# A gated 3x3 convolution: the first pair's conv taken from its own rows, and pieces of VectorE's work per pair given to ScalarE and GpSimd

## The chip, the core and the metric

The kernel runs on one core of a Trainium2 chip. The metric is the device time of one execution, in microseconds. A profile of one execution shows what each engine did: TensorE (PE, with PEld for its weight loads), VectorE (DVE), ScalarE (ACT), GpSimd (POOL) and SyncE (SP), which issues most of the DMA.

## The reference

Eight images of 256 channels and 64 x 64 pixels. Each is group normalised (32 groups of 8 channels), then a convolution with a gate per channel, tap and pixel is added to it:

```
xg = group_norm(x)
yc = relu(w_c1 @ xg + b_c1)          # 64 channels, 1x1
c  = w_c2 @ yc + b_c2                # 256 channels
yd = relu(conv3x3(xg, w_d1) + b_d1)  # 64 channels
d  = w_d2 @ yd + b_d2                # 9 taps
attn = 1 + tanh(d[tap] + c[channel])
out = x + sum over channel n and tap k of W[o, n, k] * patches[n, k] * attn[n, k]
```

## The kernel before

**Tiling.** The 256 channels are H = 2 halves of 128 partitions. An image is cut into four pairs (q = 0 to 3) of two blocks of 8 rows, so a block is 512 pixels. A pair takes 18 steps (e = 0 to 17), nine taps for each of its two blocks. Pairs are counted through all images by p (32 in all), steps by g.

**Numbers in two parts.** Nearly every value that TensorE multiplies is kept as a high and a low part in 16 bits, and a product is three matmuls: high by high, high by low, low by high. A high part is a ScalarE copy, a low part a subtraction (value minus high part), on VectorE or GpSimd.

**A step.** TensorE makes the scores `sc` of step g+4 (`scores`, L983; LEAD = 4), ScalarE takes their tanh into `t` (`tanh`, L545), VectorE makes the gated patch `u` from `t` (in PSUM the scores, in SBUF t and the rows) in `gate` (L825), ScalarE its high part `uh` (`high`, L553), VectorE its low part `ul` (`low`, L840), and TensorE adds 24 matmuls to `acc` (`outputs`, L1030). There is one buffer of `sc` and of `t`: the scores of g+1 wait for the tanh of g, the tanh of g+1 waits for the gate of g. There are two of `u`, four of `uh` and `ul`. Each engine's program is in a fixed order, and the constants at L59 to L78 say in which step of a pair a piece of other work stands.

**Other work of a pair, one pair ahead (or two).** The 3x3 conv of the 64 channels works on sums and differences of rows, the four windows of `row_window` (L361), each with a high part (`rows_high`, L559) and a low part (`row_window_low`, L368); GpSimd makes windows and low parts two pairs ahead in `split_rows` (L443), in half pieces, each of which waits for the `low` of a step (16 pieces a pair, and four quarters of `x_low` in q = 1). `conv_slots` (L1059) is 72 matmuls, half at e = 0 and half at e = 5. Its second result goes through `m12` (`keep_m12`, `m12_rest`) and `row_sums` (L1076). `channel_slots` (L1084) is the 1x1 conv from `xch` and `xcl`, `hidden_d` and `hidden_c` (L573, L579) are the two relus, `yd_rest` and `yc_rest` their low parts, `tap_products` (L1097) gives the taps' biases `dsb` (`tap_bias`, L585). VectorE cuts these in three 16-bit parts with four operations (`split_taps`, L808), one in each of the steps 12 to 15. SyncE swaps halves of `yc` with a DMA (`swap`, L325), and the first scores of a pair wait for that swap and for `dpart`.

**Once an image** there are statistics of the next one (`stats`, in q = 1), the group mean and variance over TensorE, and the reciprocal root on GpSimd (`root`, L430) with Newton's step on VectorE (`group_root`, L758). Into step 2 of three pairs in four and step 9 of q = 0 falls a `normalise` (L770).

**Ahead of the first step** all this is done for pair 0 in one chain: maxima of the weights and their scales, statistics, root, normalisation, windows and their parts on VectorE and ScalarE, conv, m12, row sums, relus, taps' biases. GpSimd and ScalarE scale and split the weights of the small convs. Sixteen warm-up matmuls (L1131) wait for `gnewton`. The weights `W` of the output are only split in the steps 1 to 9 of pair 0 (`weights_high`, `weights_low`); their maximum is `weight_max(4)` (L675), their scale `weight_scale(4, 1)`.

## Time and profile before

| | before |
|---|---|
| median of 3 runs | 2106.9 us (2106.86 to 2107.58) |
| the profiled execution | 2105.9 us |
| its span, from the first to the last instruction | 2104.1 us |
| mean granted TensorE clock | 0.994 |
| busy: PE, DVE, ACT, POOL | 97%, 89%, 75%, 35% |

The span is a little shorter than the execution's own time, which holds what lies around it. A busy share is a mean over the span. The clock of 1 is TensorE's higher level of 2.4 GHz, 0.5 the lower one of 1.2 GHz. A name such as L842 is a line of the kernel. In a timeline the columns are start, duration, engine, line, operation, the tiles written and read, their shape, and how many instructions of one kind stand in a row; brackets tell how long the engine stood idle and what released it.

### The profile page before, as it was taken

The numbers are of one execution on the slowest core, as the hardware profiler recorded it, in microseconds if no ns is written. First come the engines' busy times: TensorE is split into PE (matmuls) and PEld (weight loads), VectorE is DVE, ScalarE is ACT, GpSimd is POOL, SyncE is SP. The second block draws the span as 40 slices with busy tenths as digits, with TensorE's granted clock in tenths as the row PEclk, the third lists the DMA queues.
The fourth block names the chain that finished last, engine by engine and source line by source line (L and its number), as shares of the span: only waits on it lengthen the run. The fifth ranks groups of instructions, "written<-read, shape, count | busy, mean of one in ns | idle before, by whom it ended". The sixth has DMA issues, their size and how long they took to land.

```text
span 2104.1 us, 44720 instructions
## 1 busy us (share of the span) xinstructions
PE 2049.2 (97%) x18212; PEld 874.5 (42%) x18212; DVE 1863.6 (89%) x1918; ACT 1588.2 (75%) x2130; POOL 735.4 (35%) x551
## 2 busy tenths in 40 slices
PE   3799999999999999999999999999999999999999
PEld 1344444444444444444444444444444444444444
DVE  7999888998899888998889988899888998888887
ACT  3777878777777778777777777877777777777776
POOL 4543333433333333433334333343333334333200
PEclk9899999999999999999999999999999999999999
DMA  4131012110031110311112111130111301111101
GB/s 156 30 121 32 20 46 110 57 46 26 26 125 42 47 46 7 125 41 46 46 46 86 46 41 46 46 108 25 45 43 46 126 12 40 41 46 46 46 6 61
DMA packets 33035, 115.82 MB, mean 55 GB/s; under 512 B 3008, under 2 KB 3648, under 8 KB 32576
## 3 DMA queue, kind: packets, MB, share of 16 engines
q1 hardware_dynamic: 32400, 112.83, 15.3%
q8 instruction: 145, 2.38, 0.5%
q14 instruction: 58, 0.48, 0.1%
q10 hardware_dynamic: 432, 0.14, 0.0%
HBM read 71.01 MB, written 33.55 MB: 50 GB/s over the span
## 4 chain that ended last, share of the span: by engine, by line
PE 81%; DVE 14%; issue 2%; ACT 2%; POOL 0%; DMA 0%; SPq 0%; DVEq 0%; ACTq 0%; POOLq 0%
PE acc L1050 56%; PE yp L1069 12%; PE sc L1003 5%; DVE u L834 5%; DVE ul L842 4%; PE yp L1090 2%; PE sc L999 2%; ACT t L550 2%; DVE dhi L819 2%; PE yp L1050 1%; PE yp L1101 1%; DVE dsb L815 0%; PE yp L1080 0%; DVE bnst L733 0%; PE acc L1022 0%
## 5 line engine op out<-in xcount | busy, mean ns | idle before, releaser
L550 ACT ACTIVATE t<-sc,vec 128x512 f32<-128x512 f32 x1152 | 713.9, 659 | 446.3 <-PE sc L1003 280.7
L834 DVE SCALAR_TENSOR_TENSOR u<-t,xn 128x1024 f32<-128x1024 f32 x576 | 703.1, 1221 | 203.2 <-ACT t L550 202.2
L1050 PE MATMUL acc<-uh,wh 64*128 64x512 f16 (+1 forms) x4504 | 861.1, 377 | 0.2 <-DVE osb L854 0.2
L1050 PE MATMUL acc<-uh,wl 64*128 64x512 f16 (+1 forms) x4504 | 855.0, 374 | 0.0
L1050 PE MATMUL acc<-ul,wh 64*128 64x512 f16 (+1 forms) x4504 | 855.0, 374 | 0.0
L842 DVE TENSOR_TENSOR ul<-u,uh 128x1024 f16<-128x1024 f32 x576 | 713.8, 1239 | 7.8 <-ACT uh L557 7.8
L557 ACT ACTIVATE uh<-u 128x1024 f16<-128x1024 f32 x576 | 609.4, 1058 | 0.4 <-DVE u L834 0.4
L365 POOL TENSOR_TENSOR xt<-xn 128x528 f32<-128x528 f32 (+1 forms) x244 | 329.6, 1351 | 676.2 <-DVE ul L842 481.7
L370 POOL TENSOR_TENSOR xtl<-xt,xth 128x528 f16<-128x528 f32 (+1 forms) x244 | 353.2, 1447 | 493.6 <-DVE ul L842 478.2
L1050 PEld LDWEIGHTS acc<-uh,wh 64*128 64x128 f16 x4504 | 222.7, 94 | 383.8 <-PE acc L1050 143.1
L1050 PEld LDWEIGHTS acc<-uh,wl 64*128 64x128 f16 x4504 | 224.0, 94 | 257.8 <-issue 0.6
L1050 PEld LDWEIGHTS acc<-ul,wh 64*128 64x128 f16 x4504 | 224.5, 94 | 192.5 <-issue 0.4
L1003 PE MATMUL sc<-dpart,dsel 64*128 64x512 bf16 x1152 | 221.2, 377 | 11.4 <-ACT t L550 8.3
L1069 PE MATMUL yp<-xth,wdh 128*64 128x512 f16 x768 | 151.9, 392 | 3.1 <-DVE xtl L370 3.1
L1069 PE MATMUL yp<-xtl,wdh 128*64 128x512 f16 x768 | 150.2, 387 | 0.0
L1069 PE MATMUL yp<-xth,wdl 128*64 128x512 f16 x768 | 150.0, 387 | 0.0
L561 ACT ACTIVATE xth<-xt 128x1056 f16<-128x1056 f32 x128 | 135.8, 1080 | 11.7 <-DVE xt L365 11.0
L1003 PEld LDWEIGHTS sc<-dpart,dsel 64*128 64x128 bf16 x1152 | 59.0, 94 | 95.4 <-ACT t L550 35.8
L854 DVE SCALAR_TENSOR_TENSOR osb<-acc,wdescale,osb 128x512 f32<-128x512 f32 x126 | 88.7, 745 | 10.2 <-PE acc L1050 4.8
L733 DVE BATCH_NORM_STATS2 bnst<-xraw 128x6 f32<-128x512 f32 x128 | 82.5, 680 | 0.2 <-DMA xraw<-in_x_dram 0.2
L790 DVE TENSOR_TENSOR xcl<-xn,xch 128x1024 f16<-128x1024 f32 x50 | 80.6, 1654 | 0.0
L1069 PEld LDWEIGHTS yp<-xth,wdh 128*64 128x64 f16 x768 | 43.1, 108 | 66.3 <-issue 30.8
(124 smaller groups left out, 975.7 us busy)
## 6 DMA issues: line engine op xcount, KB each, us to landing
xraw<-in_x_dram SPq DMA_DIRECT2D x32, 1024.0 KB, 8.8
osb<-in_x_dram SPq DMA_DIRECT2D x32, 1024.0 KB, 5.0
out_dram<-osb SPq DMA_DIRECT2D x31, 1024.0 KB, 4.0
yc<-yc SPq DMA_DIRECT2D x64, 128.0 KB, 2.3
wstage<-in_w_out_dram SPq DMA_DIRECT2D x1, 1280.0 KB, 14.9
osb<-in_w_out_dram SPq DMA_DIRECT2D x1, 1024.0 KB, 16.9
out_dram<-osb SPq DMA_DIRECT2D x2, 512.0 KB, 2.8
uh<-in_w_d_dram SPq DMA_DIRECT2D x1, 576.0 KB, 3.9
```

The costliest lines, as they stand in the source:

```text
L365: return eng.tensor_tensor(xt[:, c % XT_SLOTS, part], flat(rows_of(q, first))[:, part], flat(rows_of(q, second))[:, part], op)
L370: return eng.tensor_tensor(flat(xtl[:, q % 2, w])[:, part], xt[:, c % XT_SLOTS, part], flat(xth[:, q % 2, w])[:, part], ALU.subtract)
L550: nc.scalar.activation(t[:, :, h, :], sc[:, h, :].rearrange("p (r c) -> p r c", c=COLS), ACT.Tanh, bias=vec[:, 2 + h:3 + h]).then_inc(t_do ...
L557: nc.scalar.activation(flat(uh[:, l % 4]), u[:, l % 2], ACT.Copy).then_inc(hi_done, 1)
L561: nc.scalar.activation(flat(xth[:, q % 2, WINDOWS[c]]), xt[:, c % XT_SLOTS], ACT.Copy).then_inc(xth_done, 1)
L733: ins = nc.vector.bn_stats(bnst[:, h, n, :], xraw[:, h, 512 * n:512 * n + 512])
L834: nc.vector.scalar_tensor_tensor(out=u[:, l % 2].rearrange("p (r c) -> p r c", c=COLS), in0=t[:].rearrange("p r h c -> p (r h) c"), scalar ...
L842: nc.vector.tensor_tensor(flat(ul[:, l % 4]), u[:, l % 2], flat(uh[:, l % 4]), ALU.subtract).then_inc(lo_done, 1)
L854: nc.vector.scalar_tensor_tensor(out=rows, in0=sum_of(2 * p + b)[:, m, :].rearrange("p (r c) -> p r c", c=COLS), scalar=wdescale[:, 4:5], ...
L1003: nc.tensor.matmul(sc[:, h, :], dsel[rows, b, k, :], dpart[rows, q % 2, :], start=False, stop=True, skip_group_check=True).then_inc(s_done, 1)
L1050: ins = nc.tensor.matmul(sum_of(n)[:, m, :].rearrange("p (r c) -> p r c", c=COLS)[:, rows], w[part, k, h, m * P:(m + 1) * P], v[part, l % ...
L1069: ins = nc.tensor.matmul(yp[M * half:M * half + M, 0 if pair[0] == 0 else 1, :], (wdh, wdh, wdl)[j][:, c, h, k, :], (xth, xtl, xth)[j][:, ...
```

## The change

Five things are changed.

1. Pair 0 has no windows. `x0h` and `x0l` are the high and low part of its rows (18 rows, each half of channels by itself; `xn_halves` counts the halves of the normalisation), and `conv_rows` does its conv directly from them with all nine taps: 108 matmuls in place of 72, without `m12` and `row_sums`. The channel matmuls of pair 0 read the same rows. The middle row of taps has its weights in the place of tap 8 of `wh` and `wl`, which isn't filled before.
2. The weights' small preparations are spread anew: GpSimd keeps those that the conv of pair 0 needs, VectorE takes `wcl`, the low parts of `w2` and two of the windows' taps. The warm-up matmuls no longer wait for `gnewton`. The maximum of `W` and its scale are done ahead of the first step; the matmul that spreads the maximum stands ahead of the channel matmuls of pair 0. The parts of `W` start at step 0.
3. In every pair ScalarE writes the taps' biases twice, in float32 and as their first bf16 part; `split_taps` has three operations, in steps 12 to 14.
4. In every pair GpSimd does `yc_rest`, in the slot of step 14 of `split_rows`; that makes 17 pieces a pair, 21 in q = 1. VectorE still does it for pair 0.
5. Slots and steps are moved: GpSimd's pieces start at steps 3, 2, 5 and 4 for q = 0 to 3 (before: 3, 0, 3, 3), `rows_high` and `stats` have new steps, the root stands at step 2 of q = 2 among the pieces. Pair 1's windows 0 and 1 are made by VectorE, 2 and 3 by GpSimd ahead of the loop, with low parts in halves, one in each of the steps 1 to 4.

```diff
+FIRST_PIECES_AT = 1
+LATE = 2
 DRAIN_AT = 2
 NORMALISE_AT, NORMALISE_LAST_AT = 2, 9
-STATS = {0: 1, 1: 1, 2: 3, 3: 1, 4: 1, 6: 1, 7: 1, 8: 1, 9: 6}
+STATS = {2: 4, 3: 1, 4: 1, 5: 1, 6: 1, 7: 1, 8: 1, 9: 6}
 CHAN_AT, DEV_AT, EPS_AT, ROOT_AT = 10, 16, 1, 2
 X_HIGH_AT, X_LOW_AT = 3, 9
-ROWS_HIGH_AT = (6, 9, 9, 15)
+ROWS_HIGH_AT = ((6, 9, 9, 15), (6, 9, 12, 17), (7, 11, 11, 16), (6, 10, 10, 15))
 WINDOWS = (0, 3, 1, 2)
 M12_AT, HIDDEN_D_AT, TAP_BIAS_AT, HIDDEN_C_AT = 9, 11, 12, 12
-YD_REST_AT, YC_REST_AT = 11, 14
-SPLIT_TAPS_AT = (12, 13, 14, 15)
+YD_REST_AT = 11
+YC_REST_AT = 14
+SPLIT_TAPS_AT = (12, 13, 14)
 CONV_AT = 5
 ROW_SUMS_AT, TAP_PRODUCTS_AT, CHANNEL_AT = 7, 9, 9
 MEAN_AT, VAR_AT = 12, 16
-ROWS_AT = 3
-ROWS_STATS_AT, X_LOW_AFTER = 0, 5
-ROWS_HIGH_STATS_AT = (6, 9, 10, 15)
+ROWS_AT = (3, 2, 5, 4)
+X_LOW_AFTER = 5
 XT_SLOTS = 3
...
+        x0h, x0l = rows_part(xth), rows_part(xtl)
+        wd1h = wh[:, TAPS - 1].rearrange("p h m -> p (h m)")[:, 0:nR]
+        wd1l = wl[:, TAPS - 1].rearrange("p h m -> p (h m)")[:, 0:nR]
...
+            wd1 = wd1l.rearrange("p (h k) -> p h k", h=H)
+            wd1_high = wd1h.rearrange("p (h k) -> p h k", h=H)
+            pool.wait_ge(combined, 2)
             pool.wait_ge(wscale_done, 1)
             pool.wait_ge(wd_high, 1)
             taps_scaled(0)
-            taps_scaled(3).then_inc(wd_scaled, 1)
-            pool.wait_ge(w_loaded[1], 16)
-            pool.wait_ge(wd_high, 2)
-            weights_scaled(wf_c1, wscale[:, 1:2]).then_inc(wd_scaled, 1)
+            taps_scaled(3)
+            weights_scaled(g[:, 1], wscale[:, 0:1]).then_inc(wd_scaled, 1)
             pool.wait_ge(wd_scaled, 1)
             taps_low(0)
-            taps_low(3).then_inc(wd_low, 1)
-            pool.wait_ge(combined, 2)
-            pool.wait_ge(wd_high, 3)
-            taps_scaled(1)
-            taps_scaled(2).then_inc(wd_scaled, 1)
-            pool.wait_ge(w2_loaded, 2 * 16)
-            pool.wait_ge(hscale_done, 1)
-            pool.wait_ge(w2_high, 1)
-            for n in range(2):
-                ins = weights_scaled(w2raw[n], wscale[:, 2 + n:3 + n])
-            ins.then_inc(wd_scaled, 1)
+            taps_low(3)
+            nc.gpsimd.tensor_tensor(wd1, g[:, 1], wd1_high, ALU.subtract).then_inc(wd_low, 1)
...
                 def at_gate():
+                    if (g + steps[0]) % STEPS == YC_REST_AT:
+                        pool.wait_ge(yc_high, p)
+                        pool.wait_ge(lo_done, g + steps[0] - 1 + LO0)
+                        yc_rest(nc.gpsimd, p - 1)
+                        steps[0] += 1
                     if x_low_of is not None and steps[0] == X_LOW_AFTER:
                         for quarter in range(4):
                             pool.wait_ge(lo_done, g + steps[0] - 1 + LO0)
                             x_low_quarter(x_low_of, x_low_of % PAIRS, quarter // 2, quarter % 2)
                             steps[0] += 1
+                    if root_of is not None and g + steps[0] == IMG * (root_of - 1) + ROOT_GATE:
+                        root(root_of)
                     pool.wait_ge(lo_done, g + steps[0] - 1 + LO0)
                     steps[0] += 1
...
+                if root_of is not None and g + steps[0] <= IMG * (root_of - 1) + ROOT_GATE:
+                    root(root_of)
...
-            def second_low(c):
+            pool.wait_ge(xtl_done, WIN + 2)
+            for c in (2, 3):
+                row_window(nc.gpsimd, 1, c, WHOLE).then_inc(xt_done, 1)
+            for c in (2, 3):
                 pool.wait_ge(xt_done, WIN + c + 1)
                 pool.wait_ge(xth_done, WIN + c + 1)
-                row_window_low(nc.gpsimd, 1, c, WHOLE).then_inc(xtl_done, 1)
-            second_low(0)
-            pool.wait_ge(dpart_done, 1)
-            second_low(1)
-            row_window(nc.gpsimd, 1, 2, WHOLE).then_inc(xt_done, 1)
-            pool.wait_ge(xtl_done, WIN + 1)
-            row_window(nc.gpsimd, 1, 3, WHOLE).then_inc(xt_done, 1)
-            second_low(2)
-            second_low(3)
+                for n, part in enumerate(PARTS):
+                    pool.wait_ge(lo_done, FIRST_PIECES_AT + 2 * (c - 2) + n - 1 + LO0)
+                    ins = row_window_low(nc.gpsimd, 1, c, part)
+                ins.then_inc(xtl_done, 1)
...
+                at = g + ROWS_AT[q] + (LATE if i == 0 and q == 0 else 0)
                 if q == 1 and i < B - 1:
-                    split_rows(PAIRS * i + q + 2, (q + 2) % PAIRS, g + ROWS_STATS_AT, PAIRS * i + q + 1)
+                    split_rows(PAIRS * i + q + 2, (q + 2) % PAIRS, at, PAIRS * i + q + 1, i + 1)
                 else:
-                    split_rows(PAIRS * i + q + 2, (q + 2) % PAIRS, g + ROWS_AT)
+                    split_rows(PAIRS * i + q + 2, (q + 2) % PAIRS, at)
             for i in range(B - 1):
                 ahead(i, 0)
                 ahead(i, 1)
-                root(i + 1)
                 ahead(i, 2)
                 ahead(i, 3)
             ahead(B - 1, 0)
             ahead(B - 1, 1)
+            pool.wait_ge(yc_high, PAIRS * B)
+            yc_rest(nc.gpsimd, PAIRS * B - 1)
...
-                nc.scalar.activation(dsb[:], yp[:, 0, :], ACT.Identity, bias=vec[:, 4:5]).then_inc(dsb_done, 1)
+                for out in (dsb[:], dhi[:, 0]):
+                    ins = nc.scalar.activation(out, yp[:, 0, :], ACT.Identity, bias=vec[:, 4:5])
+                ins.then_inc(dsb_done, 1)
...
+            nc.scalar.activation(wd1h.rearrange("p (h k) -> p h k", h=H), g[:, 1], ACT.Copy, scale=wscale[:, 0:1])
...
-            for c in range(WIN):
-                rows_high(0, 0, c)
-            x_high(0, 0, 0)
-            x_high(0, 0, 1)
-            keep_m12(0)
+            for h in range(H):
+                act.wait_ge(xn_halves, h + 1)
+                nc.scalar.activation(x0h[:, :, :, h], xn[:, :, 0:BR + 1, h], ACT.Copy).then_inc(xth_done, WIN // H)
             rows_high(1, 1, 0)
+            rows_high(1, 1, 1)
+            act.wait_ge(wd_low, 2)
             hidden_d(0)
             hidden_c(0)
-            rows_high(1, 1, 1)
             tap_bias(0)
+            rows_high(1, 1, 2)
+            rows_high(1, 1, 3)
...
-                if p == 0 and e == 1:
+                if p == 0 and e == 0:
                     act.wait_ge(wscale_done, 2)
                     act.wait_ge(w_loaded[2], 2 * 16)
-                if p == 0 and 1 <= e <= TAPS:
-                    weights_high(e - 1)
-                if p == 0 and e in (1, 3):
-                    rows_high(1, 1, 2 if e == 1 else 3)
+                    weights_high(0)
+                if p == 0 and e + 1 < TAPS:
+                    weights_high(e + 1)
                 if not (last and q >= PAIRS - 2):
                     for c in range(WIN):
-                        if e == (ROWS_HIGH_STATS_AT if q == 1 and not last else ROWS_HIGH_AT)[c]:
+                        if e == ROWS_HIGH_AT[q][c] + (LATE if p == 0 else 0):
                             rows_high(p + 2, (q + 2) % PAIRS, c)
...
-                maxima = sc[:, 0] if first == 0 else yp[:, 1]
+                maxima = sc[:, 0] if first == 0 else acc[:, 0]
...
+                    if p == 0 and h == 1:
+                        ins.then_inc(xn_halves, 1)
...
+                ins.then_inc(xn_halves if p == 0 else xn_done, 1)
...
                     dve.wait_ge(dsb_done, p + 1)
-                    nc.vector.tensor_copy(dhi[:, 0], dsb[:]).then_inc(dstep, 1)
-                if part == 1:
-                    dve.wait_ge(dstep, 3 * p + 1)
                     nc.vector.scalar_tensor_tensor(out=dsb[:], in0=dhi[:, 0], scalar=vec[:, 6:7], in1=dsb[:],
                                                    op0=ALU.mult, op1=ALU.add).then_inc(dstep, 1)
+                if part == 1:
+                    dve.wait_ge(dstep, 2 * p + 1)
+                    nc.vector.tensor_copy(dhi[:, 1], dsb[:]).then_inc(dstep, 1)
                 if part == 2:
-                    dve.wait_ge(dstep, 3 * p + 2)
-                    nc.vector.tensor_copy(dhi[:, 1], dsb[:]).then_inc(dstep, 1)
-                if part == 3:
-                    dve.wait_ge(dstep, 3 * p + 3)
+                    dve.wait_ge(dstep, 2 * p + 2)
                     nc.vector.scalar_tensor_tensor(out=dpart[:, q % 2], in0=dhi[:, 1], scalar=vec[:, 7:8], in1=dsb[:],
                                                    op0=ALU.mult, op1=ALU.add).then_inc(dpart_done, 1)
...
             group_dev(0)
+            dve.wait_ge(wd_high, 2)
+            nc.vector.scalar_tensor_tensor(out=wcl[:].rearrange("p h m -> p (h m)"), in0=wf_c1, scalar=wscale[:, 1:2],
+                                           in1=wch[:].rearrange("p h m -> p (h m)"), op0=ALU.mult, op1=ALU.subtract)
             group_eps(0)
+            dve.wait_ge(hscale_done, 1)
+            dve.wait_ge(w2_high, 1)
+            for n in range(2):
+                ins = nc.vector.scalar_tensor_tensor(out=w2[n][:, 1], in0=w2raw[n], scalar=wscale[:, 2 + n:3 + n],
+                                                     in1=w2[n][:, 0], op0=ALU.mult, op1=ALU.subtract)
+            ins.then_inc(w2_low, 1)
+            dve.wait_ge(wd_high, 3)
+            taps_low(1)
             group_root(0)
...
+            for h in range(H):
+                dve.wait_ge(xn_halves, h + 1)
+                dve.wait_ge(xth_done, WIN // H * (h + 1))
+                nc.vector.tensor_tensor(x0l[:, :, :, h], xn[:, :, 0:BR + 1, h], x0h[:, :, :, h],
+                                        ALU.subtract).then_inc(xtl_done, WIN // H)
+            dve.sem_inc(xn_done, 1)
+            taps_low(2).then_inc(wd_low, 1)
             normalise(0, 1, 1)
-            x_low(0, 0, 0)
-            x_low(0, 0, 1)
-            m12_rest(0)
+            dve.wait_ge(xn_done, 2)
+            for c in (0, 1):
+                row_window(nc.vector, 1, c, WHOLE).then_inc(xt_done, 1)
+            for c in (0, 1):
+                dve.wait_ge(xt_done, WIN + c + 1)
+                dve.wait_ge(xth_done, WIN + c + 1)
+                row_window_low(nc.vector, 1, c, WHOLE).then_inc(xtl_done, 1)
+            weight_max(4)
             yd_rest(0)
-            yc_rest(0)
-            weight_max(4)
             weight_diagonal(diag_w, 4).then_inc(wmax_done, 1)
-            dve.wait_ge(norm_loaded, 3 * 16)
+            dve.wait_ge(yc_high, 1)
+            yc_rest(nc.vector, 0)
+            for part in range(3):
+                split_taps(0, 0, part)
+            dve.wait_ge(wred_done, 2)
+            weight_scale(4, 1)
+            dve.wait_ge(wscale_done, 2)
...
-                if p == 0 and e == 0:
-                    dve.wait_ge(wred_done, 2)
-                    weight_scale(4, 1)
-                    dve.wait_ge(wscale_done, 2)
-                if p == 0 and 1 <= e <= TAPS:
-                    weights_low(e - 1)
+                if p == 0 and e < TAPS:
+                    weights_low(e)
...
                 if not (last and q == PAIRS - 1):
-                    if e == YC_REST_AT:
-                        yc_rest(p + 1)
...
+            def conv_rows():
+                wd1 = [w.rearrange("p (h k m) -> p h k m", h=H, k=3) for w in (wd1h, wd1l)]
+                for h in range(H):
+                    for j, k in [(j, k) for k in range(TAPS) for j in (0, 2)] + [(1, k) for k in range(TAPS)]:
+                        if j == 1 and k == 0:
+                            pe.wait_ge(xtl_done, WIN // H * (h + 1))
+                        elif j == 0 and k == 0:
+                            pe.wait_ge(xth_done, WIN // H * (h + 1))
+                        for half in range(2):
+                            ky = (k // 3 + half) % 3
+                            w = (wdh, wdh, wdl)[j][:, WIN - 1 if ky == 2 else 0, h] if ky != 1 else wd1[j // 2][:, h]
+                            r = half + ky
+                            ins = nc.tensor.matmul(
+                                yp[M * half:M * half + M, 0, :], w[:, k % 3],
+                                (x0h, x0l, x0h)[j][:, r % 2, r // 2:r // 2 + BR, h, k % 3:k % 3 + COLS],
+                                start=(h == 0 and j == 0 and k == 0), stop=(h == H - 1 and j == 1 and k == TAPS - 1))
+                ins.then_inc(rows_summed, 1)
...
-            pe.wait_ge(gnewton, 4)
             warm_w = wdh[:, 0].rearrange("p h k m -> p (h k m)")
             for n in range(WARM):
                 nc.tensor.matmul(sc[:, 0, 0:warm_w.shape[1]], warm_w[:, 0:P], warm_w, start=True, stop=True)
             pe.wait_ge(wd_low, 1)
-            conv_slots(0, 0, 0, len(slots) // 2)
-            pe.wait_ge(wd_low, 2)
-            conv_slots(0, 0, len(slots) // 2, len(slots) // 2)
+            conv_rows()
+            pe.wait_ge(wmax_done, 2)
+            nc.tensor.matmul(acc[:, 0, 0:P], ones, diag_w, start=True, stop=True).then_inc(wred_done, 1)
             pe.wait_ge(c_loaded, 2 * 16)
             pe.wait_ge(w2_low, 1)
-            row_sums(0)
             channel_slots(0, 0)
             channel_slots(0, 1)
             tap_products(0)
@@ -1147,9 +1187,8 @@
             for g in range(1, LEAD):
                 scores(g, g, 0)
                 if g == 1:
-                    pe.wait_ge(wmax_done, 2)
-                    nc.tensor.matmul(yp[:, 1, 0:P], ones, diag_w, start=True, stop=True).then_inc(wred_done, 1)
                     pe.wait_ge(dsb_done, 1)
+                    pe.wait_ge(wd_low, 2)
```

## Rows read from the trace of the kernel before

**Rows 1.** The page, part 1: busy us of each engine, share, instructions.
```profile
PE 2049.2 (97%) x18212; PEld 874.5 (42%) x18212; DVE 1863.6 (89%) x1918; ACT 1588.2 (75%) x2130; POOL 735.4 (35%) x551
```

**Rows 2.** Busy time in three stretches ahead of pair 1: PE, PEld, DVE, ACT, POOL, clock.
```profile
56.18:71.18 15.00, 10.17 (x52) 3.52 (x53) 13.78 (x15) 8.08 (x12) 9.37 (x4) 0.61 0.01 1
71.18:136.81 65.63, 61.66 (x537) 26.81 (x537) 63.53 (x64) 53.89 (x75) 33.36 (x20) 0.97 0.24 86
...
78.20:81.65 3.45, 3.45 (x22) 1.61 (x19) 3.45 (x3) 1.70 (x4) 2.61 (x2) 0.51 0.02 5
```

**Rows 3.** The same view, one stretch for each of four pairs (q = 1, 2, 3, 0).
```profile
136.81:201.71 64.90, 64.55 (x576) 27.11 (x577) 60.74 (x70) 50.10 (x68) 22.49 (x18) 1.00 0.11 37
201.71:265.67 63.96, 63.81 (x571) 26.98 (x573) 55.57 (x57) 49.52 (x68) 22.12 (x16) 1.00 0.11 38
265.67:328.68 63.01, 62.87 (x572) 26.98 (x573) 54.12 (x51) 48.53 (x65) 22.11 (x16) 1.00 0.12 39
328.68:391.88 63.20, 63.06 (x571) 27.44 (x573) 57.98 (x58) 49.03 (x67) 26.05 (x19) 1.00 0.29 105
```

**Rows 4.** The chain of waits, 264 to 300 us: start, us, what.
```profile
271.43 2.61 PE acc L1050 x24
...
286.22 4.13 PE yp L1069 x36
```

**Rows 5.** Timeline of PE, 251.3 to 252.2 us: start, us, engine, line, operation.
```profile
251.40 0.38 PE L1050 MATMUL acc<-uh,wl 64*128 64x512 f16 x2
251.93 0.39 PE L1003 MATMUL sc<-dpart,dsel 64*128 64x512 bf16 x2
```

**Rows 6.** Timeline of DVE, 244 to 255 us.
```profile
247.30 0.69 DVE L806 TENSOR_TENSOR yc<-wstage,yc 128x512 f16<-128x512 f32 x1
247.90 1.42 DVE L819 CAST dhi<-dsb 128x512 bf16<-128x512 f32 x1
```

**Rows 7.** Line 819: durations in ns, min/median/max.
```profile
L819 DVE CAST dhi<-dsb x32: 420/1415/1419, 54.8 to 2032.6; 128x512 bf16<-128x512 f32 x32
```

**Rows 8.** Timeline of DVE, around 129 us and around 190 us.
```profile
126.92 1.22 DVE L842 TENSOR_TENSOR ul<-u,uh 128x1024 f16<-128x1024 f32 x1
...
129.61 2.31 DVE L842 TENSOR_TENSOR ul<-u,uh 128x1024 f16<-128x1024 f32 x1
...
189.72 1.18 DVE L748 TENSOR_TENSOR gdev<-chan,gmean 128x2 f32<-128x2 f32 x1
```

**Rows 9.** Timeline of all engines ahead of the first step.
```profile
27.54 0.82 DVE L777 TENSOR_SCALAR xn<-xraw,gmean,rstd 128x1024 f32<-128x1024 f32 x1 [0.52 <-DVE rstd L768]
...
34.61 0.64 PE L1069 MATMUL yp<-xth,wdh 128*64 128x512 f16 x2 [3.09 <-DVE xtl L370]
...
45.68 0.38 PE L1080 MATMUL yp<-m,rmix 128*128 128x512 f16 x1 [1.57 <-DVE m L797]
...
56.18 1.47 PE L999 MATMUL sc<-yc,wc 64*128 64x512 f16 x6 [4.67 <-DVE dpart L822]
...
58.08 1.24 ACT L550 ACTIVATE t<-sc,vec 128x512 f32<-128x512 f32 x2 [5.84 <-PE sc L1003]
...
58.26 2.42 DVE L683 TENSOR_TENSOR wmax<-wpart 128x1 f32<-128x1 f32 x1
...
63.03 1.21 DVE L834 SCALAR_TENSOR_TENSOR u<-t,xn 128x1024 f32<-128x1024 f32 x1
```

**Rows 10.** Groups of instructions, 26 to 50 us: busy us, mean ns, idle before.
```profile
L561 ACT ACTIVATE xth<-xt 128x1056 f16<-128x1056 f32 x6 | 6.5, 1082 | 11.7 <-DVE xt L365 11.0 <-POOL xt L365 0.6
...
L370 DVE TENSOR_TENSOR xtl<-xt,xth 128x1056 f16<-128x1056 f32 x4 | 4.9, 1256 | 0.1
```

**Rows 11.** Timeline of ACT, 237 to 241 us; in brackets idle before, and the releaser.
```profile
237.72 0.69 ACT L587 ACTIVATE dsb<-yp,vec 128x512 f32<-128x512 f32 x1
239.11 0.78 ACT L582 ACTIVATE wstage<-yp,hbias,hscale 128x512 f32<-128x512 f32 x1 [0.71 <-PE yp L1090]
```

**Rows 12.** Tile xcl: durations in ns, min/median/max.
```profile
L438 POOL TENSOR_TENSOR xcl<-xn,xch x28: 1120/1127/1137, 146.4 to 1685.7; 128x512 f16<-128x512 f32 x28
```

61 lines of the change are left out of this document (22 added, 39 removed).

## The prediction

> **What bounds the kernel now.** Read first the busy shares: TensorE is busy for 97% of the span, VectorE for 89%, ScalarE for 75%, GpSimd for 35% [rows 1]. That is an average, so the stages come next. Before the first output matmul at 71.18 us there is one serial chain; the last 15 us of it ran at a mean granted clock of 0.61. The first pair then takes 65.63 us, with TensorE busy for 61.66 us of it [rows 2]. Four later pairs take 64.90, 63.96, 63.01 and 63.20 us, with TensorE busy for all but 0.35 us or less of each [rows 3]. The chain of waits there is almost only TensorE: 24 output matmuls take 2.61 us and 36 conv matmuls 4.13 us [rows 4]; with the two score matmuls, one distance of 0.22 us more, a step takes 2.83 us. So VectorE's 89% is no bound of its own: relief pays only where TensorE stands still for it.
>
> Where does it? Look at starts of matmuls, not at busy time: from 251.40 us, the last pair of output matmuls, to the scores at 251.93 us there are 0.53 us, where the usual distance is 0.22 us [rows 5]. After the first pair I find 38 such places, where two lines of TensorE follow each other by over 0.34 us; beyond the usual 0.22 us they hold 12.0 us. This is the ceiling of all relief in the 31 pairs behind the first. Most lie in steps 14 to 16 of a pair.
>
> Why there: in step 14 VectorE does channels' low part (0.69 us) and then a cast of 1.42 us [rows 6]. That cast took 0.42 us at its shortest and 1.415 us in the median of 32 [rows 7]. It takes long when GpSimd began a piece first. The same is seen in two other places: an operation on 2 elements takes 1.18 us, and a low part takes 2.31 us where its neighbour takes 1.22 us [rows 8].
>
> **The head, part by part.** Times are on the span's clock. Before, GpSimd scales weights ahead of the root, and its next weight operations hold up VectorE's small Newton operations; the normalisation starts at 27.54 us [rows 9]. The change takes both loads off GpSimd and gives VectorE four weight operations ahead of the root (128 to 384 wide; a subtraction 512 wide takes 0.69 us [rows 6], so about 1.3 us together, estimated between 0.8 and 2), partly in its wait for TensorE's variance. I put the normalisation at 26.0 us (25.2 to 26.8).
>
> Then the windows fall away: two ScalarE copies of 1188 elements (1.2 us each, from 1082 ns for 1056 [rows 10]) and two VectorE subtractions (1.35 us each, from 1256 ns for 1056) replace four windows, four copies and four subtractions. The first conv matmul starts when the first copy ends: 26.0 + 1.1 (half a normalisation, 0.82 us, and its single row, estimated) + 1.2 = about 28.3 us, against 34.61 us now [rows 9]. It costs more on TensorE: 108 matmuls instead of 72, 108/36 x 4.13 = 12.4 us instead of 8.3 us at full clock. The second half's inputs come at 31 us, well before its turn. End: 40.7 us. Before, there is also the rewriting of m12 and the row sums, which begin at 45.68 us [rows 9] and end about 0.5 us later. Row sums come 5.5 us sooner; if the warm-up matmuls, which now start at 23 us instead of 27.16 us, have not brought the clock up, 2 us less.
>
> What is late next: TensorE now waits, ahead of the channel matmuls and tap products, for the weights' maxima (new place of that wait). VectorE does first taps' low part (0.6), a normalisation (1.6), two windows and two low parts (4 x 1.26), the maxima (4.9) and the low part of yd, so from 30.9 us on the diagonal comes at about 44 us (the maxima, 4608 wide, at about 1.06 ns an element, estimated from the 1082 ns for 1056 and 1256 ns for 1056 of [rows 10]); TensorE stands from 40.7 to 44 us. Behind it queue 12 channel and 3 tap matmuls (2.6 + 1.3 us at the low clock, half that at the high one), ScalarE's hidden_c and its two tap biases (0.78 x 2 + 0.69 x 2 [rows 11]), the swap by DMA, and three VectorE parts (0.69 + 0.42 + 0.69, taking both of the kind as wide as channels' low part). This sums to the first scores at 52.6 us, 50.7 us at full clock; before, 56.18 us [rows 9]. So only 3.6 us of the 5.5 are left here.
>
> More comes behind it. Before, from the start of the scores (1.47 us for 6 at the low clock, 2 more) to the first gate at 63.03 us go 6.85 us, though the tanh that starts at 58.08 us (1.24 us) is done at 59.3: VectorE is held by a 1-element maximum of 2.42 us and the diagonal [rows 9]. All of that has moved ahead, so the gate follows the tanh: 52.6 + 1.9 + 1.2 = 55.7 us. From the gate to the first output at 71.18 us are 8.15 us now; TensorE is then the later one, with three groups of 12 conv matmuls at a clock that is low at first: 55.7 us to 63.3 us. First output: 63.3 us against 71.18 us, **7.9 us** gained (6.5 to 9.8).
>
> **The first pair.** Its 65.63 us hold about 6 us that later pairs don't: 3.45 us at a granted clock of 0.51 [rows 2], so 1.7 us lost, and some 4.3 us of waits of TensorE between 75 and 89 us (the same reading of distances), after VectorE was held by whole GpSimd pieces. The change does two of these pieces before the loop and cuts the other two in halves, one a step. I keep 1.7 us of the loss and take **4.3 us** (1.5 to 5.5). VectorE's weight low parts start one step earlier; they cost as much in each of nine steps as before.
>
> **Steady state.** VectorE loses per pair a 0.69 us subtraction and a 0.42 or 1.42 us cast. Its three tap parts each stand alone in a step, ahead of GpSimd's piece, so I cost the remaining cast at 0.42 us. ScalarE gets 0.69 us in step 12; there it waited 0.71 us for the channel matmuls [rows 11], which hides it. Without that cover it would push tanh 13; its slack against the next scores is 2.83 - 0.3 - 1.2 = 1.3 us. Now that cover is used up in two pairs of four: in q=2 two xth copies move from step 9 to 11 (2 x 1.0 us), in q=1 one copy comes to step 12, and waits there for a GpSimd piece of the same step (0.7 us). Followed, tanh 13 comes 1.6 us later in both: 0.4 us of TensorE in q=2, 0.1 us in q=1. GpSimd's yc_rest costs 1.13 us, as its subtraction of the same width does [rows 12], in a slot of its own; the swap has some 3 us before the scores of the next pair. But GpSimd's slots now fill 72 of 72 steps of an image (17 + 21 + 17 + 17). The root's 0.7 us and a piece beside group_root make step 2 of q=2 up to 1.9 us longer, against 2 us of slack: 0 to 0.4 us. The early collision at the start of q=1 goes (the 2.31 us low part, 0.2 us of TensorE), as pieces start at step 2. Per image the losses fall from 1.6 us (0.47, 0.52, 0.31, 0.31 for q = 0 to 3) to about 0.9 us (0, 0.1, 0.8, 0): 8 x 0.7 = **5.5 us** (-4 to 11).
>
> By the Trainium skill, page "SBUF — State Buffer", section "Who interferes with whom", VectorE and GpSimd share a port pair as an exclusive lock, and an operation with two SBUF inputs that comes second stands until the other ends. The 2.31 us low part agrees. By that rule work moved to GpSimd is not free for VectorE; it is the third rival below.
>
> **The sum.** 7.9 + 4.3 + 5.5 = 17.7 us. The profiled execution took 2105.9 us for a span of 2104.1 us; it becomes 2088.2 us. It is 1.0 us under the median of 2106.9 us, so I predict 2089.2 us.
>
> **The rivals.**
> 1. Head only: ScalarE's fuller step 12 and GpSimd's full slots give back what VectorE saves. For it: the shifted copies above. Against: three of four stalls trace to VectorE. 2106.9 - 12.2 = 2094.7 us.
> 2. Everything goes: all 12.0 us of stalls and 13 us in the head: 2082 us. Against it: the q=2 count above.
> 3. Slower: a GpSimd piece that is late by one step's phase meets the low part of each pair, as at 129.61 us, for 1.1 us, past the slack. It decides if VectorE lags over 1.3 us at step 12 to 16; then 31 x 1.1 = 34 us come on top: 2106.9 - 12.2 + 34 = 2129 us. For it: no free slot to catch up. Against: the gate, with one input in PSUM, isn't held; pieces begin behind a low part, and a gate of 1.2 us and a tap part lie ahead of the next.
> 4. The head's gain is eaten: TensorE's new wait for the maxima, at the low clock, decides the first scores (a conv done early waits anyway). Then the head gives 3.6 us, the first pair little, and the steady state little: 2101 to 2104 us.
>
> By the page "TensorE: Matmul & The Clock Gate", section "What's actually happening" (Trainium skill), the array is at the lower of two clocks when it idled and activity releases it. The 0.61 of [rows 2] agrees; in rival 4 the idle stretch ahead of the diagonal would cost that again.
>
> **Chances.** Forecast 0.45; rival 1 0.28; rival 2 0.10; rival 4 0.11; rival 3 0.06. A measurement of this kernel can tell about 0.2% (4.2 us) from no change, so faster means under 2102.7 us: 0.45 + 0.28 + 0.10 + half of rival 4, and a little of it for a mixed case: 0.89. Same: 0.05. Slower: 0.06. The range leaves out rivals 3 and 4 and the far end of 2: 2081 to 2100 us.
>
> **What would show it.** Right if the first conv matmul starts near 28 us, the first scores near 52 us, the first output near 63 us; if pairs take 64.5, 64.4, 62.7 and 62.7 us for q = 1, 2, 3, 0; if the cast is 0.42 us in its median. Wrong if TensorE waits for the maxima much longer than 3.3 us, or if ScalarE waits for xt in steps 11 and 12, or low parts of 2.3 us become frequent.

## The result, and the profile after

The kernel before took 2106.88 us in the median of six runs (2106.57 to 2107.58), the changed kernel 2090.48 us (2088.77 to 2090.78). The ratio is 0.9921, with an interval of 0.9909 to 0.9933: 16.4 us less. The forecast was 2089.2 us in a range of 2081 to 2100 us.

The profiled execution of the changed kernel took 2088.77 us for a span of 2087.0 us. It is 1.7 us under its median, and it was early in the head: with the same head, two kernels further down (e3, e11) begin pair 1 at 127.6 and 127.5 us, where it does at 125.97 us. A stand below is a place where TensorE has nothing to do, because what it needs next is late.

The page of the changed kernel, part 1 and the first line of part 4:

```profile
PE 2047.5 (98%) x18246; PEld 869.1 (42%) x18246; DVE 1796.8 (86%) x1855; ACT 1594.3 (76%) x2158; POOL 743.9 (36%) x572
...
PE 88%; ACT 5%; DVE 4%; issue 2%; DMA 0%; ACTq 0%; DVEq 0%; SPq 0%
```

Against [rows 1] VectorE lost 66.8 us of work and the kernel 17.1 us of span. So VectorE's relief is no measure of the gain. ScalarE has 5% of the chain that ended last. Where, the stretches tell.

The stretches of the changed kernel: from the first output matmul to pair 1, four pairs (q = 1, 2, 3, 0), and all from pair 1 to the end. Columns as in [rows 2]: bounds, length, busy us of PE, PEld, DVE, ACT, POOL, then granted clock, DMA share, GB/s.

```profile
62.08:125.97 63.89, 60.86 (x537) 26.18 (x537) 58.69 (x59) 53.49 (x75) 27.30 (x19) 0.97 0.24 88
125.97:2087.00 1961.03, 1954.07 (x17516) 829.26 (x17516) 1690.35 (x1706) 1516.82 (x2050) 697.74 (x530) 1.00 0.15 52
125.97:190.35 64.38, 64.38 (x575) 27.00 (x577) 59.56 (x71) 49.69 (x68) 26.01 (x22) 1.00 0.12 38
190.35:254.39 64.04, 63.81 (x572) 27.03 (x573) 54.46 (x53) 49.58 (x68) 24.23 (x19) 1.00 0.11 38
254.39:317.54 63.15, 62.98 (x571) 26.69 (x573) 52.31 (x49) 48.91 (x67) 23.77 (x18) 1.00 0.11 39
317.54:380.17 62.63, 62.63 (x571) 26.90 (x573) 54.73 (x54) 50.12 (x69) 24.51 (x19) 1.00 0.29 106
69.47:72.89 3.42, 3.42 (x22) 1.61 (x20) 3.42 (x5) 3.20 (x6) 1.86 (x2) 0.50 0.00 0
```

The same view of the kernel before, from pair 1 to the end:

```profile
136.81:2104.10 1967.29, 1957.32 (x17517) 834.79 (x17516) 1742.60 (x1765) 1509.23 (x2022) 667.38 (x496) 1.00 0.15 52
```

Three differences make up the whole. The first output comes at 62.08 us and no longer at 71.18 us [rows 2]: 9.10 us. The first pair takes 63.89 us and not 65.63 us [rows 2]: 1.74 us. From pair 1 to the end it was 1967.3 us and is 1961.0 us: 6.3 us, for 52.3 us less work of VectorE (1742.60 - 1690.35). Sum 17.1 us. By pair [rows 3]: -0.52, +0.08, +0.14 and -0.57 us for q = 1, 2, 3, 0. Two of four pairs gained nothing, which is what the experiments turn on.

The head of the changed kernel, timeline of all engines (start, us, engine, line, operation, in brackets idle before and its releaser):

```profile
25.65 0.81 DVE L798 TENSOR_SCALAR xn<-xraw,gmean,rstd 128x1024 f32<-128x1024 f32 x1
...
26.78 2.28 ACT L622 ACTIVATE xth<-xn 128x1188 f16<-128x1188 f32 x2 [4.10 <-DVE xn L803]
...
28.26 0.51 PE L1109 MATMUL yp<-xth,wdh 128*64 128x512 f16 x1
...
43.83 0.49 PE L1178 MATMUL acc<-u,uh 128*128 128x128 f32 x2 [3.20 <-DVE u L703]
...
49.73 1.55 DVE L836 SCALAR_TENSOR_TENSOR dpart<-dhi,vec,dsb 128x512 bf16<-128x512 bf16 x1
...
51.43 1.46 PE L1017 MATMUL sc<-yc,wc 64*128 64x512 f16 x6 [4.88 <-DVE dpart L836]
...
54.71 1.23 DVE L848 SCALAR_TENSOR_TENSOR u<-t,xn 128x1024 f32<-128x1024 f32 x1 [2.27 <-ACT t L562]
...
62.08 0.39 PE L1068 MATMUL acc<-uh,wh 64*128 64x512 f16 x2
```

The first conv matmul comes right behind the first of the two copies; TensorE stands 3.20 us for the diagonal of the maxima (43.49 us, u), its new wait. The first scores wait for the last tap part, which takes 1.55 us here and 0.75 us in the median of its line: a piece of GpSimd began at 49.55 us, 0.18 us ahead of it.

The line of the remaining cast, ns min/median/max, against [rows 7]:

```profile
L833 DVE CAST dhi<-dsb x32: 418/420/427, 49.3 to 2011.9; 128x512 bf16<-128x512 f32 x32
```

### The profile page after: what moved, and what is told of

It is laid out like the page before. It is cut to its first block, busy times and chain, and to the rows that moved or that the text cites. A ratio compares the mean times of both kernels' runs of the same rounds, so it can differ in the third digit from the quotient of the medians.

```text
span 2087.0 us, 44799 instructions
## 1 busy us (share of the span) xinstructions
PE 2047.5 (98%) x18246; PEld 869.1 (42%) x18246; DVE 1796.8 (86%) x1855; ACT 1594.3 (76%) x2158; POOL 743.9 (36%) x572
## 4 chain that ended last, share of the span: by engine, by line
PE 88%; ACT 5%; DVE 4%; issue 2%; DMA 0%; ACTq 0%; DVEq 0%; SPq 0%
PE acc L1068 64%; PE yp L1087 12%; PE sc L1021 6%; PE sc L1017 2%; ACT t L562 2%; PE yp L1133 1%; PE yp L1068 1%; ACT uh L569 1%; DVE ul L856 1%; ACT xth L573 1%; DVE u L848 1%; PE yp L1143 1%; ACT wstage L588 1%; ACT yd L588 0%; DVE osb L868 0%
## 5 line engine op out<-in xcount | busy, mean ns | idle before, releaser
L856 DVE TENSOR_TENSOR ul<-u,uh 128x1024 f16<-128x1024 f32 x576 | 702.1, 1219 | 7.8 <-ACT uh L569 7.8
L384 POOL TENSOR_TENSOR xt<-xn 128x528 f32<-128x528 f32 (+1 forms) x242 | 341.9, 1413 | 569.1 <-DVE ul L856 525.5
L389 POOL TENSOR_TENSOR xtl<-xt,xth 128x528 f16<-128x528 f32 x244 | 316.9, 1299 | 506.5 <-DVE ul L856 495.9
L1087 PE MATMUL yp<-xth,wdh 128*64 128x512 f16 x744 | 146.6, 391 | 0.0
L1087 PE MATMUL yp<-xtl,wdh 128*64 128x512 f16 x744 | 144.8, 386 | 0.0
L1087 PE MATMUL yp<-xth,wdl 128*64 128x512 f16 x744 | 144.7, 386 | 0.0
L573 ACT ACTIVATE xth<-xt 128x1056 f16<-128x1056 f32 x124 | 131.6, 1082 | 5.1 <-DVE xt L384 5.1
L394 POOL TENSOR_TENSOR yc<-wstage,yc 128x512 f16<-128x512 f32 x31 | 37.7, 1216 | 116.0 <-DVE ul L856 70.0
```

The costliest lines, as they stand in the source:

```text
L384: return eng.tensor_tensor(xt[:, c % XT_SLOTS, part], flat(rows_of(q, first))[:, part], flat(rows_of(q, second))[:, part], op)
L389: return eng.tensor_tensor(flat(xtl[:, q % 2, w])[:, part], xt[:, c % XT_SLOTS, part], flat(xth[:, q % 2, w])[:, part], ALU.subtract)
L573: nc.scalar.activation(flat(xth[:, q % 2, WINDOWS[c]]), xt[:, c % XT_SLOTS], ACT.Copy).then_inc(xth_done, 1)
L856: nc.vector.tensor_tensor(flat(ul[:, l % 4]), u[:, l % 2], flat(uh[:, l % 4]), ALU.subtract).then_inc(lo_done, 1)
L1087: ins = nc.tensor.matmul(yp[M * half:M * half + M, 0 if pair[0] == 0 else 1, :], (wdh, wdh, wdl)[j][:, c, h, k, :], (xth, xtl, xth)[j][:, ...
```

## The experiments

All are edits of the changed kernel unless stated. Each time is a median, with its ratio to the kernel before on the same chip.

**e1_head_only: what the head gives by itself.** The new head stays; channels' low part goes back to VectorE, the first part of the taps' biases too, and the old step tables for statistics and windows come back.

```diff
-SPLIT_TAPS_AT = (12, 13, 14)
+SPLIT_TAPS_AT = (12, 13, 14, 15)
...
-ROWS_AT = (3, 2, 5, 4)
+ROWS_AT = (3, 0, 3, 3)
...
-                        yc_rest(nc.gpsimd, p - 1)
...
-                for out in (dsb[:], dhi[:, 0]):
-                    ins = nc.scalar.activation(out, yp[:, 0, :], ACT.Identity, bias=vec[:, 4:5])
-                ins.then_inc(dsb_done, 1)
+                nc.scalar.activation(dsb[:], yp[:, 0, :], ACT.Identity, bias=vec[:, 4:5]).then_inc(dsb_done, 1)
...
+                        yc_rest(nc.vector, p + 1)
```

> The changed kernel with its changes to every pair undone: four tap parts on VectorE in steps 12 to 15, channels' low part on VectorE in step 14, the old steps for statistics, xth copies and GpSimd's pieces. Theory (two separate gains that add up): the head and pair 0 keep their 10.8 us, the 31 pairs behind go back to 1967.3 us, so the span is 2093 us and the median 2096 to 2097 us, and the cast of step 14 takes 1.42 us again. Rival (the pairs' gain hangs on the head, by another phase of the engines): 2090 to 2092 us.

Measured: 2098.19 us, 0.9957 (0.9942 to 0.9972). Pairs q = 1 to 0 take 64.89, 63.96, 63.00 and 63.21 us, as before. The second cast is dear again; its line in this kernel:

```profile
L827 DVE CAST dhi<-dsb x32: 420/1416/1420, 51.2 to 2024.7; 128x512 bf16<-128x512 f32 x32
```

So some 9 us of the gain are head and first pair, and 7.7 us (2098.19 - 2090.48) are what the other parts bring. Rival 1, no gain in the steady state, falls. The time is 1 to 2 us over what was expected, as the head and pair 0 keep less than the 10.8 us of the profiled execution.

**e2_yc_on_dve: VectorE keeps channels' low part.**

```diff
-                    if (g + steps[0]) % STEPS == YC_REST_AT:
-                        pool.wait_ge(yc_high, p)
-                        pool.wait_ge(lo_done, g + steps[0] - 1 + LO0)
-                        yc_rest(nc.gpsimd, p - 1)
-                        steps[0] += 1
...
+                    if e == YC_REST_AT:
+                        dve.wait_ge(yc_high, p + 2)
+                        yc_rest(nc.vector, p + 1)
```

> The changed kernel with channels' low part back on VectorE in step 14, in front of the last tap part; GpSimd has 16 pieces a pair. Theory (what counts is a second operation with two SBUF inputs behind a low part, since GpSimd's piece has begun by then): the last tap part grows from 0.74 us to about 1.8 us, step 14 is 1.7 us longer on VectorE, and TensorE stands 0.3 to 0.5 us in each pair more: 2100 us. Rival (only the dear cast mattered, and it stands alone in step 13 now): the tap part stays at 0.74 us, 2090 to 2092 us.

Measured: 2116.53 us, 1.0045 (1.0029 to 1.0062): slower than the kernel before, 26 us slower than the changed one. The tap part was held as expected, but the price was expected at about 10 us. The timeline of VectorE and GpSimd of this kernel:

```profile
239.20 1.22 DVE L849 TENSOR_TENSOR ul<-u,uh 128x1024 f16<-128x1024 f32 x1
...
240.33 0.69 DVE L394 TENSOR_TENSOR yc<-wstage,yc 128x512 f16<-128x512 f32 x1
240.59 1.48 POOL L389 TENSOR_TENSOR xtl<-xt,xth 128x528 f16<-128x528 f32 x1 [1.36 <-DVE ul L849]
240.94 1.68 DVE L829 SCALAR_TENSOR_TENSOR dpart<-dhi,vec,dsb 128x512 bf16<-128x512 bf16 x1
242.54 1.21 DVE L841 SCALAR_TENSOR_TENSOR u<-t,xn 128x1024 f32<-128x1024 f32 x1
```

GpSimd's piece is let go by the low part that ends at 240.42 us and starts 0.17 us behind it. VectorE's first operation behind the low part (yc, from 240.33 us) is already under way then and takes its usual 0.69 us; the second, the tap part, takes 1.68 us where it takes 0.74 us alone. Its line (744/1680/1796 ns) says that this is so in the median of 32:

```profile
L829 DVE SCALAR_TENSOR_TENSOR dpart<-dhi,vec,dsb x32: 744/1680/1796, 50.7 to 2042.4; 128x512 bf16<-128x512 bf16 x32
```

The extra is 0.69 + 0.94 = 1.63 us in one step of a pair and costs 26/31 = 0.84 us of the kernel in the mean of pairs. It is not the same in all of them. The pairs q = 1 and q = 2 of the second image:

```profile
386.09:451.35 65.26, 64.71 (x577) 27.59 (x575) 60.97 (x69) 49.47 (x68) 23.28 (x19) 1.00 0.11 38
451.35:516.91 65.56, 64.03 (x571) 27.20 (x569) 56.93 (x57) 49.73 (x69) 22.57 (x17) 1.00 0.11 37
```

The next two, q = 3 and q = 0, take 63.62 and 63.08 us. The changed kernel has 64.39, 64.03, 63.15 and 62.64 us at these four places, so the loss is 0.87, 1.53, 0.47 and 0.44 us for q = 1, 2, 3, 0. Part 4 without part 3 is e3; part 3 without part 4 is this kernel, and it is dear: the shorter row of tap parts puts its last one behind the channels' low part. With one slot less, GpSimd's later pieces also come a step earlier here; what that is worth by itself isn't shown.

**e3_taps_on_dve: the tap biases' first part stays on VectorE**, the low part on GpSimd.

```diff
-                for out in (dsb[:], dhi[:, 0]):
-                    ins = nc.scalar.activation(out, yp[:, 0, :], ACT.Identity, bias=vec[:, 4:5])
-                ins.then_inc(dsb_done, 1)
+                nc.scalar.activation(dsb[:], yp[:, 0, :], ACT.Identity, bias=vec[:, 4:5]).then_inc(dsb_done, 1)
...
+                    nc.vector.tensor_copy(dhi[:, 0], dsb[:]).then_inc(dstep, 1)
```

> The changed kernel with the taps' first part back on VectorE, four operations in steps 12 to 15, one in each; ScalarE has one activation of 0.69 us less in step 12. Theory (each of the four stands alone behind its low part and is cheap, so VectorE has room, and ScalarE's step 12 was the tight one): both casts take 0.42 us, the stand of 0.39 us in q=2 goes or halves, 2087 to 2090 us. Rival (VectorE's relief by the 0.42 us cast is what brought the pairs' gain): up to 6 us back, 2093 to 2097 us.

Measured: 2087.87 us, 0.9908 (0.9894 to 0.9923), 2.6 us less than the changed kernel. From pair 1 to the end it takes 1958.3 us, 2.7 us less; an image of four pairs (q = 1, 2, 3, 0) takes 253.76 us and not 254.20 us. The 0.44 us are one stand of TensorE ahead of scores in q = 2 (a distance of 0.61 us at 231.57 us in the changed kernel), which is gone here. Both casts take 0.42 us; the line of the second:

```profile
L834 DVE CAST dhi<-dsb x32: 419/420/1291, 51.5 to 2013.8; 128x512 bf16<-128x512 f32 x32
```

So ScalarE's step 12 was tighter than VectorE's: with the low part on GpSimd and the new steps both casts are cheap without part 3, and the second ScalarE operation costs. Which of the two freed them, the moved low part or the new steps, isn't shown, as e1 takes back both.

**e4_rows_spread: no two 1056-wide copies in one step of ScalarE.** In the rows for q = 2 and 3 the second copy of the doubled step is moved to step 13; the first pair gets a row of its own. (q = 0 keeps its double, without a stand.)

```diff
-ROWS_HIGH_AT = ((6, 9, 9, 15), (6, 9, 12, 17), (7, 11, 11, 16), (6, 10, 10, 15))
+ROWS_HIGH_AT = ((6, 9, 9, 15), (6, 9, 12, 17), (7, 11, 13, 16), (6, 10, 13, 15))
+P0_HIGH_AT = (8, 10, 13, 17)
...
-                        if e == ROWS_HIGH_AT[q][c] + (LATE if p == 0 else 0):
+                        if e == (P0_HIGH_AT if p == 0 else ROWS_HIGH_AT[q])[c]:
```

> The changed kernel with only the steps of the xth copies moved: q=2 (7, 11, 13, 16), q=3 (6, 10, 13, 15), pair 0 (8, 10, 13, 17), so that no step has two of them. Theory (ScalarE with two copies in step 10 or 11 delays the high part, that the low part, that the drain, and TensorE stands at the drain and the next scores): q=3 takes 62.6 instead of 63.15 us, q=2 63.65 instead of 64.04 us, pair 0 1 us less, in all 7 us: 2083.5 us. Rival (TensorE stands for VectorE's or GpSimd's own work): no change, 2090.5 us.

Where the stand of q = 3 came from in the changed kernel, first ScalarE, then VectorE:

```profile
284.12 2.05 ACT L573 ACTIVATE xth<-xt 128x1056 f16<-128x1056 f32 x2
286.06 1.24 ACT L562 ACTIVATE t<-sc,vec 128x512 f32<-128x512 f32 x2
287.20 0.79 ACT L588 ACTIVATE wstage<-yp,hbias,hscale 128x512 f32<-128x512 f32 x1
287.87 0.80 ACT L588 ACTIVATE yd<-yp,hbias,hscale 128x512 f16<-128x512 f32 x1
288.53 1.08 ACT L569 ACTIVATE uh<-u 128x1024 f16<-128x1024 f32 x1
...
289.64 1.23 DVE L856 TENSOR_TENSOR ul<-u,uh 128x1024 f16<-128x1024 f32 x1 [0.25 <-ACT uh L569]
290.79 1.40 DVE L868 SCALAR_TENSOR_TENSOR osb<-acc,wdescale,osb 128x512 f32<-128x512 f32 x2
```

Two copies hold the tanh, then come two hidden operations, and the high part ends at 289.6 us; the low part waits 0.25 us for it, and the two drains behind it free acc late. TensorE's output matmuls then wait for osb (the view of waits: 3.6 us in eight places of its weight loads).

Measured: 2082.05 us, 0.9881 (0.9866 to 0.9896). The same four pairs:

```profile
127.03:191.43 64.40, 64.40 (x576) 27.01 (x577) 59.56 (x71) 49.67 (x68) 25.90 (x22) 1.00 0.11 38
191.43:255.00 63.57, 63.57 (x572) 26.62 (x573) 54.37 (x53) 49.45 (x68) 24.20 (x19) 1.00 0.12 39
255.00:317.60 62.60, 62.60 (x571) 26.58 (x573) 52.33 (x49) 48.88 (x67) 23.77 (x18) 1.00 0.12 39
317.60:380.23 62.63, 62.63 (x571) 26.81 (x573) 54.72 (x54) 50.09 (x69) 24.51 (x19) 1.00 0.30 106
```

TensorE is busy for all of each, and e8 to e10 don't get below these times by over 0.03 us. From pair 1 to the end it takes 1954.0 us, 7.0 us less than the change.

**e5_norm_ahead: pair 2's normalisation ahead of the loop**, in VectorE's wait for ScalarE behind the diagonal, and no longer in the first pair's step 2.

```diff
             weight_diagonal(diag_w, 4).then_inc(wmax_done, 1)
+            normalise(0, 2, 2)
             dve.wait_ge(yc_high, 1)
...
-                if q == 0 and e == NORMALISE_AT:
+                if q == 0 and e == NORMALISE_AT and p > 0:
```

> The changed kernel with the normalisation of pair 2 of the first image taken from step 2 of pair 0 to VectorE's idle stretch ahead of the first step (43.8 to 47.3 us). Theory (in step 2 it stands 0.9 us behind a GpSimd piece and is then 2.3 us on the path; TensorE stands 2.4 us at 65.9 us and runs at the low clock after it from 69.5 to 72.9 us): the stand shrinks to under 0.7 us, the low clock at 69.5 us stays away, pair 0 takes 3 to 4 us less, 2087 us. Rival (ScalarE's two xch copies of step 3 are what TensorE stands for): the stand stays at about 2 us and the gain is under 1 us.

Measured: 2089.80 us, 0.9918 (0.9900 to 0.9935), 0.7 us less than the changed kernel, within the spread of both. In the changed kernel TensorE has one long stand there, and 1.2 us behind it the granted clock is at 0.50 (69.47 to 72.89 us):

```profile
65.86 0.35 PE L1068 MATMUL acc<-uh,wl 64*128 64x448 f16 x2
68.30 0.39 PE L1021 MATMUL sc<-dpart,dsel 64*128 64x512 bf16 x2 [2.08 <-ACT t L562]
```

VectorE's timeline has two normalisations ahead of the gate in question, the first held by GpSimd's piece of 62.87 us (1.69 us, where one takes 0.81 us in the head). In e5 they are gone, the stand shrinks from 2.43 to 1.06 us, and the clock stays high; yet the time hardly moves. The first pair alone is 1.6 us shorter (62.29 us), but its first output comes later; from the start of the normalisation to pair 1 it is 127.14 - 26.75 = 100.4 us here and 125.97 - 25.65 = 100.3 us in the changed kernel. Its stretches and ScalarE's timeline:

```profile
64.85:127.14 62.29, 59.84 (x537) 25.93 (x537) 55.74 (x56) 52.57 (x74) 27.30 (x19) 1.00 0.25 90
69.47:72.89 3.42, 3.14 (x32) 1.72 (x34) 3.19 (x4) 3.42 (x6) 0.67 (x1) 1.00 0.00 0
...
65.82 0.72 ACT L555 ACTIVATE wh<-wstage,wscale 128x512 f16<-128x512 f32 x1
66.43 2.00 ACT L579 ACTIVATE xch<-xn 128x1024 f16<-128x1024 f32 x2
68.32 1.23 ACT L562 ACTIVATE t<-sc,vec 128x512 f32<-128x512 f32 x2
```

Two things end at about the same time: VectorE's normalisations, and ScalarE's weight copy and two xch copies ahead of the tanh. Taking away one leaves the other. And new stands of TensorE appear ahead of scores, 0.4 to 0.6 us from start to start where 0.22 us is usual, between 72 and 78 us.

**e6_maximum_late: TensorE's wait for the maxima moved behind the first scores** of pair 0.

```diff
-            pe.wait_ge(wmax_done, 2)
-            nc.tensor.matmul(acc[:, 0, 0:P], ones, diag_w, start=True, stop=True).then_inc(wred_done, 1)
...
                 scores(g, g, 0)
                 if g == 1:
+                    pe.wait_ge(wmax_done, 2)
+                    nc.tensor.matmul(acc[:, 0, 0:P], ones, diag_w, start=True, stop=True).then_inc(wred_done, 1)
```

> The changed kernel with the matmul that spreads the weights' maximum back behind the scores of step 1, as before the change. Rival 4 of the prediction in small (the wait for the maximum ahead of the channel matmuls sets the first scores): TensorE goes on at 40.4 us, the scores start about 1.6 us sooner, near 49.9 us, and all of it reaches the first output (62.1 us now). Theory (what is needed first is needed anyway: the scale of the weights then comes behind the scores of step 1 and holds the first gate): scores 1.6 us sooner, first output within 0.7 us of 62.1 us, total within 1.5 us of 2090.5 us.

Measured, two runs: 2089.34 us, 0.9916 (0.9895 to 0.9937). Its normalisation starts at 26.37 us, 0.72 us behind that of the changed kernel, and its first scores come at 49.53 us, so 2.6 us sooner by that measure. Its first output comes at 63.63 us, 0.8 us later by the same measure. Its timeline shows what the first gate waits for instead:

```profile
54.18 0.29 DVE L709 TENSOR_REDUCE wmaxall<-acc 128x1 f32<-128x128 f32 x1 [4.80 <-PE acc L1189]
...
55.47 1.23 DVE L848 SCALAR_TENSOR_TENSOR u<-t,xn 128x1024 f32<-128x1024 f32 x1
```

The scale of the weights is now late, and VectorE does it ahead of the gate: the gate comes 29.1 us behind the normalisation, as in the changed kernel (54.71 - 25.65). The wait of TensorE is worth 2.6 us at the scores and nothing at the first gate: rival 4's mechanism is real and its price is not. The first output also has more of the lower clock ahead of it (0.50 from 45.40 to 62.48 us, where the changed kernel has it from 48.99 to 59.23 us), so its 0.8 us can't be put down to the move alone.

**e7_warm_late: the warm-up matmuls behind the root**, as before the change, to price them in the head.

```diff
+            pe.wait_ge(gnewton, 4)
             warm_w = wdh
```

> The changed kernel with the warm-up matmuls waiting for gnewton again, so from 25.5 instead of 23.05 us. Theory (16 warm-up matmuls at the low clock take 5 us, so the first conv matmul comes at 30.6 instead of 28.26 us; the conv's end had 0.7 us of room until VectorE is done with the maxima): first scores 1.5 to 2 us later, 2092 us. Rival (the conv's end is hidden by TensorE's wait for the diagonal): first scores unchanged, 2090.5 us.

Measured, two runs: 2092.37 us, 0.9930 (0.9909 to 0.9952), 1.9 us more. Normalisation at 27.43 us, first conv 31.85 us: 4.4 us between them and not 2.6, as the warm-up is still in TensorE's queue. The first scores come at 54.91 us, 1.7 us later than the start explains; against e4, whose head is that of the changed kernel, it is 1.1 us. The conv still runs at the high clock:

```profile
31.85:47.98 16.13, 13.53 (x119) 6.62 (x120) 13.55 (x13) 3.62 (x4) 4.82 (x2) 1.00 0.01 1
47.98:61.64 13.66, 7.99 (x35) 2.13 (x29) 7.05 (x13) 9.22 (x14) 1.19 (x1) 0.50 0.09 19
```

So the run prices a conv that starts later, and not a slower one. The stretch at 0.50 is longer as well, 13.7 us against 10.2 us in the changed kernel; the two aren't separated.

**e8_combined: e3, e4 and e5 together.** The edits are those of the three kernels.

> The version that the runs so far point to: the xth copies spread over steps as in e4, the taps' first part back on VectorE as in e3, and the normalisation of pair 2 ahead of the first step as in e5. If the three are separate, 2090.5 - 8.4 (e4) - 3.5 (e5, not yet seen) and at most 1 us of e3, whose gain was in the same stands of TensorE as e4's: 2078 us. Rival (e4 has already taken all stands in the pairs, and one more operation on VectorE costs): 2080 us or more.

Measured: 2082.42 us, 0.9882 (0.9864 to 0.9900); from pair 1 to the end 1953.8 us. That is e4's time, and not the 2078 us that separate gains would give. With the copies spread, it makes no difference from pair 1 on (1953.8 and 1954.0 us) on which engine the taps' first part stands, and pair 2's normalisation ahead of the loop gains nothing by itself, as in e5.

**e9_ahead_high: e4 and e5, and ScalarE's xch copies of pair 1 ahead of the loop too**, while it waits for the channel matmuls.

```diff
             hidden_d(0)
+            x_high(1, 1, 0)
+            x_high(1, 1, 1)
             hidden_c(0)
...
-                    if e == X_HIGH_AT:
+                    if e == X_HIGH_AT and p > 0:
```

> e4 (xth copies spread) with two things of pair 0 moved into idle stretches ahead of the first step: the normalisation of pair 2 on VectorE and the two xch copies of pair 1 on ScalarE (step 3 before). In e5 the first alone shortened the stand of TensorE near 66 us from 2.4 to 1.1 us and kept the clock high, and gained nothing. Theory (ScalarE's copies and VectorE's work of steps 2 and 3 end at the same time, so both have to go): the stand near 66 us goes, pair 0 takes 1.5 to 3 us less than in e4, 2079.5 us. Rival (what sets pair 0 is VectorE's 2.93 us a step with the weights' low parts, up to its step 9): 2081.5 to 2082.5 us.

Measured: 2080.39 us, 0.9873 (0.9856 to 0.9889). That is 1.7 us less than e4 and 2.0 us less than e8. The stand near 66 us is gone. The first pair:

```profile
64.61:124.83 60.22, 59.42 (x537) 25.46 (x537) 55.96 (x57) 51.26 (x72) 27.39 (x19) 1.00 0.26 93
```

It takes 63.02 us in e4 and 61.88 us in e8. So the normalisation moved alone gains nothing, and with the copies it gains. Moving the copies alone was not tried.

**e10_ahead_all: e9, and VectorE's two xcl subtractions of pair 1 ahead of the loop as well.**

```diff
             normalise(0, 2, 2)
+            x_low(1, 1, 0)
+            x_low(1, 1, 1)
...
-                    if q != 1 or last:
+                    if (q != 1 or last) and p > 0:
```

> e9 with the two xcl subtractions of pair 1 also moved from step 9 of pair 0 to VectorE's idle stretch ahead of the first step, where they are 0.4 us longer than its idle time. Theory (step 9 of pair 0, a lump of xcl, m12 and a normalisation on VectorE, is what the second half of pair 0 waits for): 2 to 3 us less than e9, 2077 us. Rival (TensorE's 12 conv groups and the row sums bound pair 0 from step 5 on): the same as e9.

Measured: 2079.28 us, 0.9867 (0.9852 to 0.9882), the fastest here, 11.2 us less than the change and 27.8 us less than the kernel before. Over e9 it is only 1.1 us, within the spread, where 2 to 3 us were expected. ScalarE is gone from the chain that ended last, as it already is in e4. The shares by engine:

```profile
PE 97%; DVE 2%; DMA 0%; issue 0%; ACT 0%; SPq 0%; DVEq 0%; ACTq 0%
```

The first pair and the rest, busy time by stretch:

```profile
64.50:124.24 59.74, 59.15 (x537) 25.36 (x537) 53.27 (x55) 51.66 (x73) 26.45 (x19) 1.00 0.26 94
...
124.24:2078.20 1953.96, 1949.86 (x17517) 825.03 (x17516) 1689.69 (x1706) 1515.32 (x2050) 697.01 (x530) 1.00 0.15 52
```

**e11_piece_early: GpSimd's yc_rest let go by the gate, not by the low part**, so that it lies beside VectorE's low part and the cast, once a pair.

```diff
-                        pool.wait_ge(lo_done, g + steps[0] - 1 + LO0)
+                        pool.wait_ge(u_done, g + steps[0] + U0)
                         yc_rest(nc.gpsimd, p - 1)
```

> The changed kernel with GpSimd's yc_rest let go by the gate instead of by the low part behind it, so it starts about 1.1 us sooner and has the port when VectorE comes to the cast (or the low part). This is rival 3 of the prediction in one place of each pair. Theory (a hold-up of about 1 us in step 13 is taken up by VectorE's room in the steps behind, 0.5 us each, as TensorE has 1.3 us of it): the cast takes 1.2 to 1.5 us again, the total rises by under 4 us, to 2090 to 2094 us. Rival 3 (each hold-up reaches TensorE): 31 x 1 us, 2120 us.

Measured: 2098.31 us, 0.9956 (0.9941 to 0.9971), 7.8 us more. The cast is held every time, and the piece is longer as well:

```profile
L833 DVE CAST dhi<-dsb x32: 420/1382/1387, 50.1 to 2020.3; 128x512 bf16<-128x512 f32 x32
...
L394 POOL TENSOR_TENSOR yc<-wstage,yc x31: 1733/1981/2007, 106.0 to 2016.6; 128x512 f16<-128x512 f32 x31
```

0.96 us more on VectorE in a step costs 7.8/31 = 0.25 us in the mean of pairs. But it falls on one pair in four. The pairs q = 1 and q = 2 of the second image:

```profile
382.49:446.89 64.40, 64.40 (x576) 27.05 (x574) 60.12 (x68) 49.49 (x68) 24.06 (x19) 1.00 0.11 38
446.89:511.79 64.90, 64.13 (x572) 27.48 (x570) 56.20 (x56) 49.73 (x69) 25.16 (x19) 1.00 0.11 38
```

Against the changed kernel that is 0.01 us more in q = 1 and 0.87 us more in q = 2; q = 3 and q = 0 are unchanged (63.15 and 62.64 us). So VectorE has at least 0.96 us of slack there in three pairs of four, and 0.1 us in q = 2, the pair in which ScalarE's two copies are late already. Whether they are the reason isn't shown: this edit was not made on e4.

## Why the prediction was right, and where it was not

**The head, 7.9 us forecast, 9.10 us in the profiled execution.** The normalisation was put at 26.0 us and came at 25.65; the first conv matmul 28.3 and 28.26; the diagonal 44 and 43.8; the scores 50.7 to 52.6 and 51.43; the gate 55.7 and 54.71; the first output 63.3 and 62.08. The new wait of TensorE, 3.3 us forecast, is 3.20 us. Each of these places is within 1.3 us of its forecast, with the same thing late at each; the 0.8 us that the last tap part is held ahead of the first scores were not in the working. Part of the surplus is the early start of this execution: in e3 to e10 the normalisation starts at 26.4 to 27.4 us. By the medians the head gained about 16.4 - 6.3 - 1.7 = 8.4 us, an estimate that takes the two other terms as the traces have them. How the gain of the head divides between the conv without windows, the spread of the weights' work and the early maximum isn't shown, since no run takes back the first two.

**The first pair, 4.3 us forecast, 1.74 us measured: the term that was mis-sized.** The prediction's step was "I keep 1.7 us of the loss and take 4.3 us": it summed the stands of TensorE and the low clock, as if each could be had separately. The low bound of 1.5 us was the nearer one. The 6 us were there (e10's first pair is 65.63 - 59.74 = 5.9 us shorter), but this change takes less than a third of them. Stands remain (2.43 us near 66 us and 1.27 us near 102.6 us), since the change shifts the windows' copies by two steps in this pair and so puts two in one step again, and since ScalarE's copies and VectorE's normalisations coincide. e5 and e9 showed it: VectorE's chain removed alone, 0.7 us at most; both removed and the copies spread (e9), the pair takes 60.2 us. The 1.7 us kept for the low clock in 69.47 to 72.89 us are too much as well. No run changes the clock alone, but e6, whose pair 0 has the same instructions, has a clock of 1.00 in its whole first pair and takes 63.09 us where the changed kernel takes 63.89 us at 0.97, and from the normalisation to pair 1 both take 100.3 us.

**The steady state, 5.5 us forecast, 6.26 us measured: right in its sum, not in its parts.** That q = 2 lost 0.4 us less than forecast and q = 3 0.45 us more is luck for the sum. q = 0: -0.47 forecast, -0.57 measured; q = 1: -0.42 and -0.52; q = 2: +0.5 and +0.08. Of the 0.8 us of loss forecast in q = 2, the copies' part (0.4 us) is there, as e4 takes 0.47 us away; the root beside a piece (up to 0.4 us) cost nothing. **q = 3 is the step that failed:** a loss falling from 0.31 us to 0 was forecast, and the pair became 0.14 us longer. VectorE's relief was counted, and ScalarE was not followed: the change moves both copies of step 9 to step 10, ahead of the hidden operations, and that chain (two copies, tanh, hidden, high part, low part, drain, TensorE) costs 0.55 us a pair. With the copies apart (e4) q = 3 takes 62.60 us, about the 62.7 us of the forecast. The ceiling of 12.0 us for all stands behind the first pair was low too: e4 takes 1967.3 - 1954.0 = 13.3 us away there.

**The cover of ScalarE's added 0.69 us** was costed at nothing where ScalarE waited 0.71 us [rows 11], and said to be used up in q = 2. So it is: e3, without the addition, loses only the stand of q = 2 and gains 2.6 us; e8 against e4 says that the addition costs nothing once the copies are apart.

**VectorE's slack** was put at 1.3 us in the third rival, for every pair. At its place in e11 it is 0.1 us in q = 2 and at least 0.96 us in the others; e2's 1.63 us leave 0.1 us in q = 2, 0.8 us in q = 1 and 1.2 us in q = 3 and 0. This did not matter behind the first pair of the changed kernel, where no piece holds a tap part (one does ahead of the loop, at 49.73 us), but a change with part 3 and without part 4 (e2) is slower than the kernel before. The rival's other term holds: the gate reads `t` from PSUM (not from SBUF, as the section on a step has it), and no piece ever held it.

```profile
L848 DVE SCALAR_TENSOR_TENSOR u<-t,xn x576: 1205/1225/1226, 54.7 to 2074.0; 128x1024 f32<-128x1024 f32 x192
```

**The sum** came within 1.3 us of the median (2089.2 and 2090.48 us). Part of that is luck: a head that gave more, a first pair that gave 2.6 us less and a steady state that gave 0.8 us more than forecast made up for each other.

By the Trainium skill, page "SBUF — State Buffer", section "Who interferes with whom", an operation of VectorE with two SBUF inputs or in a two-port mode and one of GpSimd exclude each other, and the one that issues first keeps the shared ports until it ends. The runs agree: the tap part takes 1.68 us and not 0.74 us in e2, the cast 1.38 us and not 0.42 us in e11.

**The rivals.** Rival 1 (head only) falls by e1. Rival 2 (everything goes) names 2082 us; the changed kernel does not reach it, e4 does, with the steps of the copies moved. Rival 3 falls as a whole, since the kernel is faster; its mechanism is e2's and e11's. Rival 4 falls by e6: the wait for the maxima exists, and without it the gate waits for the scale of the weights.

## What to carry to other kernels

Look for where the bounding engine stands and follow each stand back through all the engines ahead of it: here a relief of 52 us on VectorE behind the first pair was worth 6 us, and two long copies of ScalarE in one step took part of that back. Before a stand is counted as gain, look for a second chain that ends at the same time; here the first chain moved alone gained nothing, and an idle stretch ahead of the loop had room for both. In these kernels a piece for GpSimd cost little where VectorE's short operation was the first behind the one that lets the piece go, and 0.94 to 1 us where it was the second (e2, e11's cast, the cast before the change). A mean over pairs hides where a hold-up costs: read it pair by pair.

## What the runs showed of the hardware that was not expected

The same hold-up of VectorE costs by place: 0.96 us more a pair cost 0.87 us in q = 2 and 0.01 us or less in the other three (e11). An operation held by GpSimd holds it in turn: yc_rest takes 1.21 us in the changed kernel and 1.98 us in e11.

The granted clock says little of the time by itself. The first pair has 3.42 us at 0.50 in the changed kernel and none in e5 and e6, whose times are 0.7 and 1.1 us less, near the spread of the runs. In the head the stretch at 0.50 lies differently from kernel to kernel, though the instructions are the same: 48.99 to 59.23 us in the changed kernel, 46.56 to 60.21 us in e4.

The start of the normalisation, with the same instructions ahead of it, lies between 25.65 and 27.16 us in the changed kernel, e3, e4 and e6, so single profiled executions of these kernels can differ by 1.5 us for no reason in the edit. Why it varies stays open.
